# One exponential over two PSUM banks in place of two, in the position attention of a four-stage kernel

## The chip, the cores and the metric

The kernel runs on one core of a Trainium2 chip. The metric is the device time of one execution in microseconds, the median over several runs. Each kernel is also run once under the hardware profiler, and the rows below come from that execution.

## What is computed

A batch of 16 sequences of 512 tokens with 256 features goes through four residual layers, each behind a layernorm: a spectral mix with a small attention, a mixture of 8 experts, position attention, and the same mixture again. The change lies in position attention:

```python
qkv = x @ W_in + b_in                      # x: 16 x 512 x 256, 16 heads of 16
scores = einsum('bhqd,bhkd->bhqk', q, k) / sqrt(16)
attn = softmax(scores + bias, axis=-1)     # bias from rel_emb, 512 x 512 a head
out = einsum('bhqk,bhkd->bhqd', attn, v)
return out @ W_out + b_out
```

## The kernel before

Each engine has its instructions written out in order by hand, with semaphores between them. Position attention (`position_attention`) goes through 16 batches; each has 32 **slots**, numbered t = 0 to 31. A slot handles two heads (e = 0 and 1) for one tile of 128 rows. What an engine does in slot t is written in its function `slot(b, kind, t)`.

In a slot, TensorE does in this order:
- `score` (L1554): scores of 128 queries by 512 keys for both heads, which VectorE reads (L1412) to find each query's greatest score. The two heads' matmuls use different rows of the array and run side by side.
- `score_T` (L1567, L1574): the scores again, transposed (128 keys by 512 queries), with that maximum subtracted by extra rows of the product, and 8 small products that add the bias. This lags 13 slots behind `score`. ScalarE takes their exponential (L1295) with a scale from a column, and writes `probsT` in SBUF.
- in every odd slot, with few exceptions at the ends, `weigh` (L1591): values by exponentials, for one of 4 tiles of keys. It uses exponentials that are at least three slots old.
- in the slots named in the table `USES`: projections and turns through one shared bank `misc` (L1519, L1529, L1540, L1628). In most even slots there is one projection and no `weigh`. Once in 8 slots the output of 4 heads is turned (L1606) and VectorE scales it (L1435, L1443).

The eight PSUM banks are: three for `score` (`s_ps`), three for `score_T` (`t_ps`), one for the output (`o_ps`), one for `misc`. Both sets of three are shared out by one rule:

```python
def bank(ps, e, t):
    return ps[0] if e == 0 else ps[1 + t % 2]
```

So head 0 always has the first bank, and head 1 alternates between the two others. Before `score_T` of transposed slot V (V counts them over all batches), TensorE waits for `exp_done` to be 2V - 1 or more. This is the first exponential of the slot before: it frees the first bank, and the second exponential of that slot may still run, since the second head now writes the other bank.

ScalarE also moves other results out of PSUM: L1301 (the output, once in 8 slots), L1270 and L1309 (turned rows), L1279 and L1283 (queries and keys). Its order against the exponentials is fixed. At the end of the stage, kind `"end"`, the last 13 transposed slots run with no new `score`.

Of the kernel before, what the change touches and what calls it, by code (L numbers as in the profile page):

```python
# [5 lines left out]
F32 = mybir.dt.float32  # L6
# [5 lines left out]
ACT = mybir.ActivationFunctionType  # L12
# [3 lines left out]
P = 128  # L16
# [11 lines left out]
def need(eng, s, value):  # L28

    if not (isinstance(value, int) and value <= 0):  # L30
        eng.wait_ge(s, value)
# [870 lines left out]
def position_attention(nc, C):  # L902

    D, S, B, H = C.D, C.S, C.B, C.H
# [6 lines left out]
    GROUP = SLOTS // (H // HG)  # L911
# [11 lines left out]
    with ExitStack() as ctx:  # L923
        def sb(name, shape, dt=F32):
            return ctx.enter_context(nc.sbuf_tensor(f"b_{name}", shape, dt))

        def sem(name):
            return ctx.enter_context(nc.semaphore(f"b_{name}"))

        s_ps = [ctx.enter_context(nc.psum_tensor(f"b_s_ps{n}", [P, S], F32)) for n in range(3)]  # L930
        t_ps = [ctx.enter_context(nc.psum_tensor(f"b_t_ps{n}", [P, S], F32)) for n in range(3)]
        o_ps = ctx.enter_context(nc.psum_tensor("b_o_ps", [P, S], F32))
        misc = ctx.enter_context(nc.psum_tensor("b_misc", [P, S], F32))

# [7 lines left out]
        probsT = sb("probsT", [P, QT, HG, S])  # L942
# [17 lines left out]
        s_unscale = sb("s_unscale", [P, 1])  # L960
# [54 lines left out]
        t_done = sem("t_done")  # L1015
        exp_done = sem("exp_done")
# [67 lines left out]
        def batch_of(b, kind, i):  # L1084

            return b if kind == "start" or i >= 2 else b + 1
# [13 lines left out]
        def bank(ps, e, t):  # L1100

            return ps[0] if e == 0 else ps[1 + t % 2]

        with nc.Block() as block:
# [160 lines left out]
            @block.scalar  # L1265
            def _(act):
                def take_xT(b, kind, k):
                    act.wait_ge(misc_done, uses_before(b, kind, f"xT{k}") + 1)
                    need(act, rows_split, 2 * turns_before(b, kind, f"xT{k}"))
                    act.activation(turned32[:, k, :], misc[:, :], ACT.Copy).then_inc(misc_free, 1)  # L1270

                def take_qk(b, kind, i):

                    nb = batch_of(b, kind, i)
                    side, m = i % 2, i // 2
                    act.wait_ge(misc_done, uses_before(b, kind, f"qk{i}") + 1)
                    need(act, split_step, 2 * (nb * 4 + i - 1))
                    if side == 0:
                        act.activation(proj[:, 0, :].rearrange("p (b a) -> p a b", a=A)[:, ::-1, :],  # L1279
                                       misc[:, :].rearrange("p (a b) -> p a b", a=A), ACT.Identity,  # L1280
                                       bias=b_cols[:, 0, m:m + 1], scale=qk_take[:, 0:1]).then_inc(misc_free, 1)
                    else:
                        act.activation(proj[:, 1, :], misc[:, :], ACT.Identity,  # L1283
                                       bias=b_cols[:, 1, m:m + 1], scale=qk_take[:, 1:2]).then_inc(misc_free, 1)

                def slot(b, kind, t):
                    if lags(kind, t, SCORE_T):
                        v = (t - SCORE_T) % SLOTS
                        V = b * SLOTS + (t - SCORE_T)
                        kt, hp = v % GROUP // 2, v % 2  # L1290
                        if hp == 0:
                            need(act, pv_done, b * (SLOTS // 2) + ((t - SCORE_T) // 2 - 3))
                        for e in range(2):
                            act.wait_ge(t_done, V * 2 + e + 1)
                            act.activation(probsT[:, kt, 2 * hp + e, :], bank(t_ps, e, t)[:, :], ACT.Exp,  # L1295
                                           scale=s_unscale[:, 0:1]).then_inc(exp_done, 1)
                    if of_group(kind, t, WEIGH[-1]):
                        n = b * 4 + (t - WEIGH[-1]) // GROUP
                        act.wait_ge(pv_done, n * 4 + 4)
                        need(act, o_turned, n)  # L1300
                        act.activation(o_sb[:, :], o_ps[:, :], ACT.Copy).then_inc(o_taken, 1)  # L1301
                    for k in range(2):
                        if taken_in(kind, t, f"xT{k}"):
                            take_xT(b, kind, k)
                        if taken_in(kind, t, f"oT{k}"):

                            act.wait_ge(misc_done, uses_before(b, kind, f"oT{k}") + 1)
                            need(act, rows_split, 2 * turns_before(b, kind, f"oT{k}"))
                            act.activation(turned32[:, k, :].rearrange("p (a b) -> p b a", a=A)[:, :, ::-1],  # L1309
                                           misc[:, :].rearrange("p (b a) -> p b a", a=A), ACT.Copy,  # L1310
                                           scale=v_take[:, 0:1]).then_inc(misc_free, 1)
                    for i in range(4):
                        if taken_in(kind, t, f"qk{i}"):
                            take_qk(b, kind, i)

                take_xT(0, "start", 0)
                take_xT(0, "start", 1)
                act.wait_ge(scale_step, ROWS_SCALED)
                for w, hi, lo, at in W_PARTS:
                    act.activation(hi, w, ACT.Copy, scale=split_scale[:, at:at + 1]).then_inc(w_hi_ready, 1)  # L1320
                act.wait_ge(scale_step, TAKES_SCALED)
                for i in range(2):
                    take_qk(0, "start", i)
                act.wait_ge(ext_turned, 2)
                act.wait_ge(scale_step, ALL_SCALED)
                for n, (lo, hi) in enumerate(((0, S), (S, TABLE))):
                    act.activation(table[:, lo:hi], t_ps[n][:, 0:hi - lo], ACT.Copy,
                                   scale=b_scale[:, 0:1]).then_inc(table_hi, 1)
                all_batches(act, slot)

            @block.vector
# [179 lines left out]
            def _(pe):  # L1511
# [45 lines left out]
                def score_T(b, t):  # L1557

                    v = (t - SCORE_T) % SLOTS
                    V = b * SLOTS + (t - SCORE_T)  # L1560
                    g, kt, hp = v // GROUP, v % GROUP // 2, v % 2
                    if v % GROUP == 0:
                        pe.wait_ge(max_in[g], MAX_READ * (b + (1 if t >= SCORE_T else 0)))
                    need(pe, exp_done, V * 2 - 1)
                    for e in range(2):
                        rows = slice(HALF * e, HALF * e + R_END)
                        pe.matmul(bank(t_ps, e, t)[:, :], stacks[1][rows, g, hp, kt * P:(kt + 1) * P], stacks[0][rows, g, hp, :],  # L1567
                                  start=True, stop=False)
                    for c in range(4):
                        for e in range(2):  # L1570
                            h = HG * g + 2 * hp + e
                            rows, cols = slice(HALF * e, HALF * (e + 1)), slice(32 * c, 32 * (c + 1))
                            at, width = 8 * kt + 2 * c + S - A * (h + 1), A * (h + 1)
                            ins = pe.matmul(bank(t_ps, e, t)[cols, 0:width], eye2[rows, :], table[rows, at:at + width],  # L1574
                                            start=False, stop=True, tile_position=(HALF * e, 32 * c))
                            if c == 3:
                                ins.then_inc(t_done, 1)

                def weigh(b, kind, t, kt):

                    g = group_of(t, WEIGH[kt])
                    n = b * 4 + (t - WEIGH[kt]) // GROUP
                    pe.wait_ge(exp_done, n * (2 * GROUP) + 4 * (kt + 1))
                    if kt == 0:
                        need(pe, o_scaled, n)
                    if g == 0 and kt % 2 == 0:

                        pe.wait_ge(misc_free, uses_before(b, kind, f"v{kt // 2}") + 1)
                    for h in range(HG):
                        at = (g * HG + h) * (HD + 1)  # L1590
                        ins = pe.matmul(o_ps[32 * h:32 * (h + 1), :], v_sb[:, kt, at:at + 32], probsT[:, kt, h, :],  # L1591
                                        start=(kt == 0), stop=(kt == QT - 1), tile_position=(0, 32 * h))
                    ins.then_inc(pv_done, 1)
# [674 lines left out]
```

## Time and profile before

| what | us |
|---|---|
| median of three runs | 2390.89 (2390.13 to 2392.83) |
| the profiled execution | 2389.6 |
| its span, first to last instruction | 2387.8 |
| busy in the span: TensorE, VectorE, ScalarE, GpSimd | 2115.9, 1828.7, 1281.0, 785.8 |
| position attention's slots, from the first L1554 | 936 to 1955 |

PE is TensorE's matmuls, PEld its weight loads, DVE VectorE, ACT ScalarE, POOL GpSimd, SPq the queue of DMA issues. An engine's busy time says how much of the span it works, and not whether it sets the end: that is read from who waits for whom in a stage. Matmuls of a pair that run side by side are counted once. Names of buffers stand without their numbers (`b_t_ps` for all three banks).

### The profile page before, as it was taken

How to read it: one execution, taken by the hardware profiler on the slowest of the kernel's cores; microseconds unless marked ns; L12 is line 12 of the kernel's file. 1: busy time of each engine (PE TensorE's matmuls, PEld its weight loads, DVE VectorE, ACT ScalarE, POOL GpSimd, SP SyncE). 2: the span in 40 equal slices, each digit the busy share in tenths (PEclk: the TensorE clock that was granted, in tenths of full speed). 3: DMA queues.
4: the chain of work that ended last, by engine and by line, in shares of the span. 5: the costliest groups of instructions: out<-in, count | busy, mean ns of one | idle time of the engine just before them, and what ended most of it. 6: DMA issues, size and time to landing. Idle time of an engine off the chain costs nothing. (4 is left out here: it accounts for less than half of the span.)

```text
span 2387.8 us, 50588 instructions
## 1 busy us (share of the span) xinstructions
PE 2115.9 (89%) x15981; PEld 988.4 (41%) x15981; DVE 1828.7 (77%) x5653; ACT 1281.0 (54%) x2639; POOL 785.8 (33%) x830
## 2 busy tenths in 40 slices
PE   5699899759999983999999999999999965999998
PEld 4588457624444430233333333333333322444443
DVE  6699345478888865788888888888888836888886
ACT  6655245323333321677777777777777752333332
POOL 3444112113443433233333333333332211343443
PEclk7799999979999995899999999999999996999999
DMA  7000000120000000111111111111111100000000
GB/s 219 1 0 0 1 1 2 38 103 0 0 0 0 0 2 27 47 47 47 42 47 47 46 43 44 46 41 44 46 47 42 47 23 16 27 18 26 18 26 27
DMA packets 87275, 77.41 MB, mean 32 GB/s; under 512 B 32574, under 2 KB 77470, under 8 KB 86446
## 3 DMA queue, kind: packets, MB, share of 16 engines
q1 hardware_dynamic: 87094, 75.13, 10.8%
q8 instruction: 97, 1.59, 0.3%
q14 instruction: 84, 0.69, 0.1%
HBM read 49.34 MB, written 25.73 MB: 31 GB/s over the span
## 5 line engine op out<-in xcount | busy, mean ns | idle before, releaser
L1412 DVE CUSTOM_DVE_ANT_0 b_biased<-b_s_ps,b_bias_tab 128x512 bf16<-128x512 f32 x1024 | 665.5, 687 | 166.8 <-PE b_s_ps L1554 146.1
L1295 ACT ACTIVATE b_probsT<-b_t_ps,b_s_unscale 128x512 f32<-128x512 f32 x1024 | 648.0, 686 | 221.0 <-PE b_t_ps L1574 216.2
L1860 ACT ACTIVATE part_f<-experts__f,gscaled_f 128x256 f32<-128x256 f32 x512 | 215.0, 471 | 426.6 <-PE experts__f L2111 426.6
L2111 PE MATMUL experts__f<-w_hi_f,xT_hi_f 128*128 128x512 f16 x1024 | 391.8, 383 | 0.0
L2111 PE MATMUL experts__f<-w_lo_f,xT_hi_f 128*128 128x512 f16 x1024 | 390.5, 381 | 0.0
L2111 PE MATMUL experts__f<-w_hi_f,xT_lo_f 128*128 128x512 f16 x1024 | 390.2, 381 | 0.0
L1815 POOL TENSOR_TENSOR pair_f<-part_f 128x512 f32<-128x512 f32 x128 | 166.5, 1301 | 439.2 <-ACT part_f L1860 439.2
L1591 PE MATMUL b_o_ps<-b_probsT,b_v_sb 128*32 128x512 f32 x2048 | 275.4, 609 | 30.4 <-DVE b_o_tok L1443 27.1
L1973 DVE SCALAR_TENSOR_TENSOR acc_f<-experts__f,gscaled_f,acc_f 128x256 f32<-128x256 f32 x384 | 185.8, 484 | 73.2 <-PE experts__f L2111 60.5
L1554 PE MATMUL b_s_ps<-b_k_stacks,b_q_stacks 48*128 48x512 f16 x1024 | 204.1, 395 | 31.7 <-DMA b_k_stacks<-b_probsT 19.1
L1567 PE MATMUL b_t_ps<-b_q_stacks,b_k_stacks 52*128 52x512 f16 x1024 | 197.5, 382 | 9.2 <-ACT b_probsT L1295 7.4
L1222 POOL TENSOR_TENSOR b_parts<-b_xn,b_zero 128x512 f16<-128x512 f32 x64 | 68.0, 1063 | 410.1 <-ACT b_xn L1279 339.0
L1554 PEld LDWEIGHTS b_s_ps<-b_k_stacks,b_q_stacks 48*128 48x128 f16 x1024 | 49.3, 93 | 279.8 <-DVE b_q_max L1412 194.2
L1574 PE MATMUL b_t_ps<-b_table,b_eye 64*32 64x32 f16 (+7 forms) x4096 | 162.8, 288 | 0.0
L2111 PEld LDWEIGHTS experts__f<-w_hi_f,xT_lo_f 128*128 128x128 f16 x1024 | 100.6, 98 | 122.5 <-issue 2.8
L2111 PEld LDWEIGHTS experts__f<-w_hi_f,xT_hi_f 128*128 128x128 f16 x1024 | 100.2, 98 | 116.0 <-issue 2.6
L2111 PEld LDWEIGHTS experts__f<-w_lo_f,xT_hi_f 128*128 128x128 f16 x1024 | 100.7, 98 | 96.4 <-issue 2.2
L1574 PEld LDWEIGHTS b_t_ps<-b_table,b_eye 64*32 64x32 f16 x4096 | 57.4, 89 | 191.0 <-issue 191.0
L1907 DVE TENSOR_SCALAR xn_f<-xres,mv_f,rstd_f 128x256 f32 (+1 forms) x128 | 87.7, 744 | 20.8 <-POOL rstd_f L1809 20.8
L1212 POOL TENSOR_TENSOR b_xT_hi<-b_turned,b_zero 128x512 f16<-128x512 f32 x32 | 33.3, 1040 | 205.9 <-ACT b_turned L1270 199.0
L386 POOL TENSOR_TENSOR h_filt<-h_filt,h_product 128x224 f32<-128x224 f32 x96 | 73.7, 768 | 77.7 <-ACT h_product L402 65.9
L1818 POOL TENSOR_TENSOR rest_f<-pair_f 128x256 f32<-128x256 f32 x128 | 93.4, 730 | 14.7
(246 smaller groups left out, 3637.1 us busy)
## 6 DMA issues: line engine op xcount, KB each, us to landing
b_q_stacks<-b_q_parts SPq DMA_DIRECT2D x384, 32.0 KB, 1.8
b_k_stacks<-b_k_parts SPq DMA_DIRECT2D x384, 32.0 KB, 1.8
xres<-in_x_dram SPq DMA_DIRECT2D x16, 512.0 KB, 4.2
b_q_parts<-b_parts SPq DMA_DIRECT2D x32, 256.0 KB, 2.0
b_k_parts<-b_parts SPq DMA_DIRECT2D x32, 256.0 KB, 2.0
out_dram<-xres SPq DMA_DIRECT2D x16, 512.0 KB, 2.9
b_bias_tab<-b_ext SPq DMA_DIRECT2D x1, 4352.0 KB, 12.5
w_f<-in_few_dram SPq DMA_DIRECT2D x2, 2048.0 KB
```

The source lines that it names most:

```text
L1295: act.activation(probsT[:, kt, 2 * hp + e, :], bank(t_ps, e, t)[:, :], ACT.Exp, scale=s_unscale[:, 0:1]).then_inc(exp_done, 1)
L1412: dve.tensor_tensor_reduce(out=biased[:, t % 2, e, :], in0=bank(s_ps, e, t)[:, :], in1=bias_tab[:, window * S:(window + 1) * S], scale=1.0 ...
L1554: pe.matmul(bank(s_ps, e, t)[:, :], stacks[0][rows, g, hp, qt * P:(qt + 1) * P], stacks[1][rows, g, hp, :], start=True, stop=True).then_in ...
L1567: pe.matmul(bank(t_ps, e, t)[:, :], stacks[1][rows, g, hp, kt * P:(kt + 1) * P], stacks[0][rows, g, hp, :], start=True, stop=False)
L1574: ins = pe.matmul(bank(t_ps, e, t)[cols, 0:width], eye2[rows, :], table[rows, at:at + width], start=False, stop=True, tile_position=(HALF ...
L1591: ins = pe.matmul(o_ps[32 * h:32 * (h + 1), :], v_sb[:, kt, at:at + 32], probsT[:, kt, h, :], start=(kt == 0), stop=(kt == QT - 1), tile_p ...
L1815: pool.tensor_tensor(pair[:, b, :, :], part[:, b, 0:2, :], part[:, b, 2:4, :], ALU.add).then_inc(pair_ready, 1)
L1818: pool.tensor_tensor(rest[:, b, :], pair[:, b, 0, :], pair[:, b, 1, :], ALU.add).then_inc(rest_ready, 1)
L1860: act.activation(part[:, j % 2, e - 4, :], main[n][:, h * D:(h + 1) * D], ACT.Copy, scale=gscaled[:, par, j, e:e + 1]).then_inc(scalar_fre ...
L1907: dve.tensor_scalar(xn[:, j, :], xres[:, bass.ds(G * TG + j, 1), :].rearrange("p a d -> p (a d)"), mv[:, j, 0:1], rstd[:, j:j + 1], ALU.su ...
L1973: dve.scalar_tensor_tensor(acc[:, j, :], main[n][:, h * D:(h + 1) * D], gscaled[:, par, j, e:e + 1], acc[:, j, :] if e else x_tile, ALU.mu ...
L2111: ins = pe.matmul(main[n][:, :], xs[:, par, j, k, :], ws[:, k, n * 512:(n + 1) * 512], start=(m == 0), stop=(m == 3 * KD - 1))
```

## The change

The three banks for `score_T` become one PSUM tensor of three banks, at the same place. ScalarE's two exponentials of a slot become one instruction that reads 2 x 512 columns: banks 0 and 1, or 0 and 2 by a step of two banks. It writes the two neighbouring tiles of `probsT` that were written before. It waits for both heads' scores, and `exp_done` goes up once a slot. TensorE's two waits on it are counted anew: `score_T` waits for all exponentials of the slot before, `weigh` for the same slots as before.

```diff
-        t_ps = [ctx.enter_context(nc.psum_tensor(f"b_t_ps{n}", [P, S], F32)) for n in range(3)]
+        t_banks = ctx.enter_context(nc.psum_tensor("b_t_ps", [P, 3, S], F32))
+        t_ps = [t_banks[:, n, :] for n in range(3)]
...
                         if hp == 0:
                             need(act, pv_done, b * (SLOTS // 2) + ((t - SCORE_T) // 2 - 3))
-                        for e in range(2):
-                            act.wait_ge(t_done, V * 2 + e + 1)
-                            act.activation(probsT[:, kt, 2 * hp + e, :], bank(t_ps, e, t)[:, :], ACT.Exp,
-                                           scale=s_unscale[:, 0:1]).then_inc(exp_done, 1)
+                        act.wait_ge(t_done, V * 2 + 2)
+                        act.activation(probsT[:, kt, 2 * hp:2 * hp + 2, :], t_banks[:, 0:2 + t % 2:1 + t % 2, :], ACT.Exp,
+                                       scale=s_unscale[:, 0:1]).then_inc(exp_done, 1)
...
-                    need(pe, exp_done, V * 2 - 1)
+                    need(pe, exp_done, V)
...
-                    pe.wait_ge(exp_done, n * (2 * GROUP) + 4 * (kt + 1))
+                    pe.wait_ge(exp_done, n * GROUP + 2 * (kt + 1))
```

ScalarE's order before, in one batch, between the exponentials of slots around t = 3 (L1279 takes the projected queries from `misc`; `b_pv_done` says that `weigh` has read the tile that is written anew):

```order
L1279 ACTIVATE b_xn<-b_misc,b_b_cols,b_qk_take 128x32x16 [waits b_split_step,b_misc_done]
L1295 ACTIVATE b_probsT<-b_t_ps,b_s_unscale 128x512 [waits b_t_done,b_pv_done]
L1295 ACTIVATE b_probsT<-b_t_ps,b_s_unscale 128x512 [waits b_t_done]
L1309 ACTIVATE b_turned<-b_misc,b_v_take 128x16x32 [waits b_rows_split,b_misc_done]
L1295 ACTIVATE b_probsT<-b_t_ps,b_s_unscale 128x512 [waits b_t_done] x2
L1295 ACTIVATE b_probsT<-b_t_ps,b_s_unscale 128x512 [waits b_t_done,b_pv_done]
L1295 ACTIVATE b_probsT<-b_t_ps,b_s_unscale 128x512 [waits b_t_done]
L1301 ACTIVATE b_o_sb<-b_o_ps 128x512 [waits b_o_turned,b_pv_done]
```

And ScalarE's order in the changed kernel, around the exponentials of slots 8 and 9 (L1284 and L1271 are L1283 and L1270 of before, one line further down):

```order
L1284 ACTIVATE b_xn<-b_misc,b_b_cols,b_qk_take 128x512 [waits b_split_step,b_misc_done]
L1295 ACTIVATE b_probsT<-b_t_ps,b_s_unscale 128x1024 [waits b_t_done,b_pv_done]
L1301 ACTIVATE b_o_sb<-b_o_ps 128x512 [waits b_o_turned,b_pv_done]
L1309 ACTIVATE b_turned<-b_misc,b_v_take 128x16x32 [waits b_rows_split,b_misc_done]
L1295 ACTIVATE b_probsT<-b_t_ps,b_s_unscale 128x1024 [waits b_t_done]
```

Two rows of 512 columns became one of 1024 with the same waits together; nothing else moved against it. TensorE's order in a pair of short slots, the same before and after but for the value waited for (`b_eye` times `b_table` are the bias products):

```order
L1554 MATMUL b_s_ps<-b_k_stacks,b_q_stacks 128x512 [waits b_max_done]
L1554 MATMUL b_s_ps<-b_k_stacks,b_q_stacks 128x512
L1567 MATMUL b_t_ps<-b_q_stacks,b_k_stacks 128x512 [waits b_exp_done]
L1567 MATMUL b_t_ps<-b_q_stacks,b_k_stacks 128x512
L1574 MATMUL b_t_ps<-b_table,b_eye 32x416
L1574 MATMUL b_t_ps<-b_table,b_eye 32x448
...
L1591 MATMUL b_o_ps<-b_probsT,b_v_sb 32x512 [waits b_exp_done]
L1591 MATMUL b_o_ps<-b_probsT,b_v_sb 32x512 x3
```

What stands behind L1567 on TensorE waits with it.

## Rows read from the trace of the kernel before

**Rows 1.** The page: the span, and the costliest groups of instructions, ScalarE's exponentials.

```profile
span 2387.8 us, 50588 instructions
...
L1295 ACT ACTIVATE b_probsT<-b_t_ps,b_s_unscale 128x512 f32<-128x512 f32 x1024 | 648.0, 686 | 221.0 <-PE b_t_ps L1574 216.2
```

**Rows 2.** Busy time by window: PE, PEld, DVE, ACT, POOL, granted clock, DMA.

```profile
962.00:1900.00 938.00, 886.03 (x9242) 302.08 (x9242) 773.92 (x2458) 726.85 (x1144) 313.76 (x281) 0.99 0.17 45
1900.00:1955.00 55.00, 45.81 (x512) 15.31 (x508) 27.20 (x86) 40.93 (x66) 4.41 (x4) 1.00 0.04 8
```

**Rows 3.** Timeline: L1567 of t = 13, and 32 slots later.

```profile
1396.34 0.38 PE L1567 MATMUL b_t_ps<-b_q_stacks,b_k_stacks 52*128 52x512 f16 x2
...
1458.23 0.38 PE L1567 MATMUL b_t_ps<-b_q_stacks,b_k_stacks 52*128 52x512 f16 x2
```

**Rows 4.** Timeline (start, length), slots t = 14 and 15.

```profile
1398.62 0.38 PE L1567 MATMUL b_t_ps<-b_q_stacks,b_k_stacks 52*128 52x512 f16 x2
...
1399.24 1.27 ACT L1295 ACTIVATE b_probsT<-b_t_ps,b_s_unscale 128x512 f32<-128x512 f32 x2
...
1399.98 0.10 PEld L1567 LDWEIGHTS b_t_ps<-b_q_stacks,b_k_stacks 52*128 52x128 f16 x2
1400.14 0.38 PE L1567 MATMUL b_t_ps<-b_q_stacks,b_k_stacks 52*128 52x512 f16 x2
...
1400.60 1.07 PE L1591 MATMUL b_o_ps<-b_probsT,b_v_sb 128*32 128x512 f32 x8
1400.79 1.27 ACT L1295 ACTIVATE b_probsT<-b_t_ps,b_s_unscale 128x512 f32<-128x512 f32 x2 [0.28 <-PE b_t_ps L1574]
...
1401.82 0.38 PE L1567 MATMUL b_t_ps<-b_q_stacks,b_k_stacks 52*128 52x512 f16 x2
```

**Rows 5.** Timeline, four further starts of L1567 (t = 27 to 30), with two exponentials.

```profile
1423.39 0.38 PE L1567 MATMUL b_t_ps<-b_q_stacks,b_k_stacks 52*128 52x512 f16 x2
...
1424.10 1.27 ACT L1295 ACTIVATE b_probsT<-b_t_ps,b_s_unscale 128x512 f32<-128x512 f32 x2 [0.30 <-PE b_t_ps L1574]
...
1425.13 0.38 PE L1567 MATMUL b_t_ps<-b_q_stacks,b_k_stacks 52*128 52x512 f16 x2
...
1425.80 1.27 ACT L1295 ACTIVATE b_probsT<-b_t_ps,b_s_unscale 128x512 f32<-128x512 f32 x2 [0.44 <-PE b_t_ps L1574]
...
1426.66 0.38 PE L1567 MATMUL b_t_ps<-b_q_stacks,b_k_stacks 52*128 52x512 f16 x2
...
1428.46 0.38 PE L1567 MATMUL b_t_ps<-b_q_stacks,b_k_stacks 52*128 52x512 f16 x2
```

**Rows 6.** ScalarE by form: from PSUM 256 and 512 columns, from SBUF 512 and 1024.

```profile
L1860 ACT ACTIVATE part_f<-experts__f,gscaled_f 128x256 f32<-128x256 f32 x512 | 215.0, 471 | 426.6 <-PE experts__f L2111 426.6
...
L1870 ACT ACTIVATE w_hi_f<-w_f,scale_f 128x1024 f16<-128x1024 f32 x8 | 8.5, 1136 | 26.6 <-DVE scale_f L2012 26.6
...
L1320 ACT ACTIVATE b_w_in_hi<-b_w_in,b_split_scale 128x512 f16<-128x512 f32 x3 | 1.9, 709 | 0.0
...
L1327 ACT ACTIVATE b_table<-b_t_ps,b_b_scale 128x512 f16<-128x512 f32 x1 | 0.7, 678 | 0.0
```

**Rows 7.** Timeline of ScalarE where the projected queries are taken.

```profile
1411.51 1.28 ACT L1279 ACTIVATE b_xn<-b_misc,b_b_cols,b_qk_take 128x512 f32<-128x512 f32 x1
1412.57 1.24 ACT L1295 ACTIVATE b_probsT<-b_t_ps,b_s_unscale 128x512 f32<-128x512 f32 x2
```

**Rows 8.** Who waited for whom, 1000 to 1900 us: total, times, longest.

```profile
PE b_o_ps L1591 <- DVE b_o_tok L1443: 27.1, 43, 1.2
```

**Rows 9.** Timeline in the last slots.

```profile
1944.13 0.39 PE L1567 MATMUL b_t_ps<-b_q_stacks,b_k_stacks 52*128 52x512 f16 x2 [0.57 <-ACT b_probsT L1295]
...
1944.95 1.26 ACT L1295 ACTIVATE b_probsT<-b_t_ps,b_s_unscale 128x512 f32<-128x512 f32 x2 [0.30 <-PE b_t_ps L1574]
...
1945.76 0.39 PE L1567 MATMUL b_t_ps<-b_q_stacks,b_k_stacks 52*128 52x512 f16 x2
```

**Rows 10.** Timeline, L1591 after the longest such wait.

```profile
1388.47 1.94 PE L1591 MATMUL b_o_ps<-b_probsT,b_v_sb 128*32 128x512 f32 x8 [1.21 <-DVE b_o_tok L1443]
```

## The prediction

> **What bounds the kernel now.** I read the page first: ScalarE runs 1024 exponentials of 686 ns, 648 us of a 2387.8 us span, and stands idle 221.0 us ahead of them, nearly all of it for the transposed scores of TensorE [rows 1]. So ScalarE is not short of time. Then the windows: in the middle of position attention TensorE is busy 886 of 938 us at a granted clock of 0.99, VectorE 774, ScalarE 727 [rows 2]. 512 slots share this stretch and the 55 us behind it. One batch of 32 slots takes 1458.23 - 1396.34 = 61.9 us [rows 3], or 1.93 us a slot on the mean.
>
> The mean hides two sorts of slot, so I went to the timeline. Read there how one slot hands over to the next [rows 4]. In the slot that begins at 1398.62 (a projection slot, t = 14) the first exponential starts at 1399.24, lasts 0.69 us, and the weights of the next slot's L1567 load at 1399.98, 0.05 us after its end; the matmul follows at 1400.14. Its slot took 1.52 us. The next (t = 15, with a product of weights and values, L1591) goes from 1400.14 to 1401.82, 1.68 us; there the exponential had ended at 1401.48, and TensorE's own queue set the start. In both, the second exponential (1.27 us from the start of the first to the end of the second) is still running when the next slot's matmuls begin: it ends at 1400.51 and 1402.06. That overlap is what the three banks buy: the first bank is freed after 0.69 us, and the second head writes to the other of its two banks.
>
> Not all slots are so short. By the same view, with the starts of L1567 over one batch, 18 of the 32 slots are short: 11 without L1591 (about 1.5 to 1.6 us) and 7 with it (1.7 to 1.85). A further stretch shows both kinds: 1.74, 1.53, 1.80 us [rows 5]. The other 14 take 2.0 us and more, for turns, two projections or waits elsewhere; two of them (t = 3 and 8) wait for ScalarE itself.
>
> **The change, part by part.** *Instructions.* 1024 exponentials of 512 columns become 512 of 1024. No row shows an exponential of 1024. Its cost, from the nearest rows: reading SBUF with a scale from a column, 512 columns take 709 ns and 1024 take 1136, so 427 more; reading PSUM, 256 take 471 and 512 take 678, which makes 414 for 512 more [rows 6]. So 687 + 414 to 427 = 1101 to 1114 ns. I take 1114, after the one row that has 1024 elements. The upper end is that two banks cost as two instructions do, 1.27 us; the lower end is the 1101. The Trainium skill ("ScalarE: Activation LUTs", What ACT_TABLE_LOAD costs) gives a fixed part and a slope from which I estimate 1132 ns; the sum would then be about 5 us larger.
>
> ScalarE so saves 0.16 us a slot, 512 x 0.16 = 80 us of busy time. It is off the path except where ScalarE holds up TensorE: the exponential behind the 1.28 us of L1279, which had to wait until 1412.57 [rows 7].
>
> *The wait.* The first bank is now freed when the whole instruction is done: 1.11 us after its start and not 0.69, 0.43 later. No new wait stands in TensorE's order, but the old one on the exponentials ends later, and everything behind it on TensorE's queue (the bias products, L1591, the projections, the next scores for VectorE) moves with it. Also the start: the instruction waits for the second head's last matmul, some 0.015 us behind the first's.
>
> *The new floor of a slot* is the loop score, exponential, next score: from L1567 to the start of the exponential, + 0.015 + 1.114, + 0.05 to the next L1567.
> - Without L1591: 0.62 + 1.18 = 1.80 against 1.52 now [rows 4], and 0.67 + 1.18 = 1.85 against 1.53 [rows 5]. Over the 11 of a batch it is 0.28 to 0.33: 11 x 0.32 = 3.5 us.
> - With L1591: 0.65 + 1.18 = 1.83 against 1.68, and 0.71 + 1.18 = 1.89 against 1.74: 0.15 each, 7 x 0.15 = 1.0 us.
> - t = 8, where ScalarE starts late as it is: 0.35 us, as much as the others without L1591. At t = 3, behind L1279, the 0.43 is met by the 0.16 saved on the exponential before it, and by TensorE having come later: nothing.
> - The long slots: their floor of 1.8 to 2.0 us lies under what they take. Nothing added.
>
> Gross 4.9 us a batch. *What is given back:* TensorE that comes later finds VectorE readier. In 1000 to 1900 us TensorE waits 27.1 us, 43 times, at L1591 for VectorE's scaled output [rows 8], three times and 1.9 us a batch; a delay of 0.3 us before such a wait vanishes in it. Between nothing and 1.9 I take 0.8: three such waits at 0.3 less one that is short. Net 4.1 us a batch, 16 x 4.1 = 66 us.
>
> *The tail.* In the last 12 slots there are no new scores to make, and the loop is bare: 1.63 us between two L1567, with 0.57 us of waiting ahead of the first [rows 9]. The exponential starts 0.82 after L1567 [rows 9], so the floor is 2.00, about 0.4 more in each, 4.8 us, of which 1.9 is counted already. +3.
>
> VectorE, GpSimd and the DMA queues issue the same as before; the reads of SP wait for finished score slots, and a slot that is 0.13 us longer gives them more room. The two FFN stages and the spectral layer are untouched.
>
> Sum: 66 + 3 = 69 us. 2389.6 (profiled execution: a span of 2387.8 and 1.8 around it) + 69 = 2458.6; the median of the runs is 1.3 above the profiled one, so **2460 us**. Each 10 ns on the exponential is worth 19 floors x 16 x 10 ns = 3 us.
>
> **A rule against the change.** Row first: the next L1567 loads its weights 0.05 us after the first exponential ends, while the second runs [rows 4]. The Trainium skill ("Perfetto Trace Analysis", Matmuls) asks that independent matmul groups rotate through PSUM banks so that ScalarE empties one while the next fills; by it, holding both banks to the end takes the overlap away, as the floor above does. Another ("VectorE: DVE Perf Modes", The TRN2 errata) says that one large instruction pays once what small ones pay each, and would have the 80 us of ScalarE as the gain; that is the first rival.
>
> **The rivals.**
> - *Faster: ScalarE's relief counts.* For it: t = 3 and t = 8 wait for ScalarE, and 2 x 16 x 0.16 = 5 us would come back, 2386 us. It decides only if the first bank is not wanted until 0.43 us later than it is freed now. Against: 0.05 us of slack in rows 4. 0.03.
> - *No change: the delay vanishes in VectorE.* VectorE is busy 774 of 938 us [rows 2] and TensorE often stands behind it. If a short slot's delay were made good in the next long one, all 4.9 us of a batch would be gone: 2391 us. Against: the long slots are full of TensorE's own work (886 of 938 us busy), and the waits that could absorb it come to 1.9 us. 0.05. If those 1.9 us all absorb it, 3.0 net: 2442, inside the forecast.
> - *Two banks cost as two instructions.* The floor rises by another 0.16: 19 x 16 x 0.16 = 48 us, 2508 us. For it: nothing; no row reads two banks. 0.05.
> - *The clock falls.* TensorE will stand idle 0.3 to 0.4 us in 11 slots of 32. After an idle of 1.21 us a product L1591 of 1.07 us took 1.94 [rows 10], at the lower of the two levels, and that slot lost about 1 us. Two such more a batch would be 32 us: 2492. Against: in 1900 to 1955, with TensorE busy 46 of 55 us and waits of 0.57, the clock is 1.00 [rows 2, 9]. 0.06.
> - The forecast, the loop: 0.81, by itself 2440 to 2480.
>
> **How the numbers follow.** The give-back of 0 to 1.9 us a batch makes -17 to +13 us, the exponential's 1101 to 1132 ns -4 to +5. With a little of the rivals at each end: 2436 to 2482. A measurement of this kernel tells about 0.2%, 5 us. Faster 0.03 and a little for what I don't see: 0.04; same 0.05; slower 0.91.
>
> **What the profile of the changed kernel would show.** L1295: 512 times, near 1114 ns, some 570 us busy. The interval of L1567 in the short slots: 1.80 to 2.0 us in both kinds, with the weights of L1567 loaded 0.05 us after the end of each exponential; more and longer waits of TensorE for ScalarE at L1567, one in each of some 300 slots; fewer waits of TensorE for VectorE. One batch: 66 us for 61.9. The granted clock of the stage still 0.98 or above, and the stages around it unchanged. I'm wrong if the exponential of 1024 is far from 1.11 us, if the batch grows by under 2 us though the floor is there (more is given back than TensorE's rows of waits show), or if the short slots stay at 1.52 us.

## The result, and the profile after

The changed kernel takes 2466.7 us (2464.8 to 2468.39, four runs) against 2391.86 us (2390.13 to 2394.79, four runs). The ratio is 1.0311, with a 95% interval of 1.0294 to 1.0329: 3.1% slower, or 75 us where 69 were forecast.

The page after: the span, and the groups that answer to [rows 1], with L1567 beside them.

```profile
span 2466.6 us, 50076 instructions
...
L1295 ACT ACTIVATE b_probsT<-b_t_ps,b_s_unscale 128x1024 f32<-128x1024 f32 x512 | 569.0, 1111 | 358.4 <-PE b_t_ps L1574 357.1
...
L1567 PE MATMUL b_t_ps<-b_q_stacks,b_k_stacks 52*128 52x512 f16 x1024 | 200.0, 386 | 53.2 <-ACT b_probsT L1295 47.7
```

The exponential of 1024 columns takes 1111 ns. ScalarE works 79 us less in this group and stands idle 137 us more before it. TensorE has the same matmuls as before; it now stands idle 53 us in front of its own L1567, 48 of them for ScalarE.

The same places as in [rows 4] and [rows 3], in the timeline after: t = 14 and 15, then the starts of L1567 at t = 13 and 32 slots later.

```profile
1365.89 0.38 PE L1567 MATMUL b_t_ps<-b_q_stacks,b_k_stacks 52*128 52x512 f16 x2
...
1366.55 1.11 ACT L1295 ACTIVATE b_probsT<-b_t_ps,b_s_unscale 128x1024 f32<-128x1024 f32 x1 [0.18 <-PE b_t_ps L1574]
...
1367.71 0.10 PEld L1567 LDWEIGHTS b_t_ps<-b_q_stacks,b_k_stacks 52*128 52x128 f16 x2 [0.44 <-ACT b_probsT L1295]
1367.72 0.39 PE L1567 MATMUL b_t_ps<-b_q_stacks,b_k_stacks 52*128 52x512 f16 x2
...
1368.42 1.11 ACT L1295 ACTIVATE b_probsT<-b_t_ps,b_s_unscale 128x1024 f32<-128x1024 f32 x1 [0.75 <-PE b_t_ps L1574]
...
1369.58 0.10 PEld L1567 LDWEIGHTS b_t_ps<-b_q_stacks,b_k_stacks 52*128 52x128 f16 x2 [0.30 <-ACT b_probsT L1295]
1369.59 0.39 PE L1567 MATMUL b_t_ps<-b_q_stacks,b_k_stacks 52*128 52x512 f16 x2
```

```profile
1363.61 0.39 PE L1567 MATMUL b_t_ps<-b_q_stacks,b_k_stacks 52*128 52x512 f16 x2 [0.27 <-ACT b_probsT L1295]
...
1429.95 0.39 PE L1567 MATMUL b_t_ps<-b_q_stacks,b_k_stacks 52*128 52x512 f16 x2 [0.27 <-ACT b_probsT L1295]
```

Slot t = 14 goes from 1365.89 to 1367.72, 1.83 us for 1.52; t = 15 takes 1.87 for 1.68. In each, the weights of the next L1567 load 0.05 us after the exponential has ended (1366.55 + 1.11 = 1367.66, 1368.42 + 1.11 = 1369.53), and it is the exponential that they wait for. The matmul follows its weights at once (1367.71 and 1367.72), where in [rows 4] it came 0.16 us behind them. A batch takes 66.3 us for 61.9.

Who waited for whom from 1000 to 1900 us, after:

```profile
PEld b_t_ps L1567 <- ACT b_probsT L1295: 88.2, 220, 0.9
...
PE b_t_ps L1567 <- ACT b_probsT L1295: 33.1, 138, 0.6
...
PE b_o_ps L1591 <- DVE b_o_tok L1443: 19.9, 40, 0.8
...
PEld b_o_ps L1606 <- ACT b_o_sb L1301: 0.2, 1, 0.2
```

and before, for three of them (the fourth is [rows 8]):

```profile
PEld b_t_ps L1567 <- ACT b_probsT L1295: 13.8, 30, 0.5
...
PEld b_o_ps L1606 <- ACT b_o_sb L1301: 10.0, 28, 0.6
...
PE b_t_ps L1567 <- ACT b_probsT L1295: 3.2, 15, 0.2
```

The wait of L1567's weights grew from 30 times to 220, that of its matmul from 15 to 138. The 900 us hold 14.5 batches before and 13.6 after. Two other waits shrank, the one for VectorE's scaled output (27.1 to 19.9 us, and the longest from 1.2 to 0.8) and the one for ScalarE's copy of the output: a later TensorE finds both further on. The granted clock of the middle of the stage is 1.00 after, and was 0.99 with three short stretches at the lower level. This is one of them, before (PEclk is the seventh figure behind the window, 0.50 here), and then the middle and the tail after:

```profile
1388.50:1391.90 3.40, 3.40 (x21) 0.46 (x22) 1.81 (x7) 0.15 (x1) 2.24 (x1) 0.50 0.28 90
```

```profile
990.00:2008.00 1018.00, 935.81 (x9409) 320.31 (x9407) 782.26 (x2488) 668.52 (x671) 309.84 (x277) 1.00 0.15 41
2009.00:2016.00 7.00, 5.74 (x46) 0.92 (x44) 0.00 (x0) 3.34 (x3) 0.00 (x0) 0.58 0.00 0
```

### The profile page after: what moved, and what is told of

Same layout as the page of the kernel before. It is cut to its first block and busy times, and to the rows that moved or that the text cites. A ratio compares the mean times of both kernels' runs of the same rounds, so it can differ in the third digit from the quotient of the medians.

```text
span 2466.6 us, 50076 instructions
## 1 busy us (share of the span) xinstructions
PE 2164.9 (88%) x15981; PEld 1006.8 (41%) x15981; DVE 1827.9 (74%) x5653; ACT 1209.1 (49%) x2127; POOL 786.3 (32%) x830
## 5 line engine op out<-in xcount | busy, mean ns | idle before, releaser
L1295 ACT ACTIVATE b_probsT<-b_t_ps,b_s_unscale 128x1024 f32<-128x1024 f32 x512 | 569.0, 1111 | 358.4 <-PE b_t_ps L1574 357.1
L1591 PE MATMUL b_o_ps<-b_probsT,b_v_sb 128*32 128x512 f32 x2048 | 275.0, 608 | 25.6 <-DVE b_o_tok L1443 21.9
L1567 PE MATMUL b_t_ps<-b_q_stacks,b_k_stacks 52*128 52x512 f16 x1024 | 200.0, 386 | 53.2 <-ACT b_probsT L1295 47.7
L1567 PEld LDWEIGHTS b_t_ps<-b_q_stacks,b_k_stacks 52*128 52x128 f16 x1024 | 51.4, 93 | 153.1 <-ACT b_probsT L1295 116.5
```

The lines of the kernel that those rows point to most:

```text
L1295: act.activation(probsT[:, kt, 2 * hp:2 * hp + 2, :], t_banks[:, 0:2 + t % 2:1 + t % 2, :], ACT.Exp, scale=s_unscale[:, 0:1]).then_inc(exp ...
```

## The experiments

The ratio of each is to the kernel before, on the same chip; in microseconds it is that share of 2391. "The wide exponential" is the one over two banks. Where a time per slot is called a median, it is that of the intervals of `score_T` over the batches in the middle of the stage.

### The wait without the wide instruction, and the late start alone

The first keeps the two exponentials and makes `score_T` wait for both:

```diff
-                    need(pe, exp_done, V * 2 - 1)
+                    need(pe, exp_done, V * 2)
```

> The kernel before with its two exponentials, but score_T waits for both exponentials of the slot before (the wait of the changed kernel without the wide instruction). Loop theory (the first bank held to the end of the slot's exponentials is what costs): two instructions hold it 1.27 us where the wide one holds it 1.11, so the short slots should take 1.95 to 2.1 us, and the whole 30 to 40 us more than the changed kernel: 2497 to 2507 us. Rival (the wide instruction itself, its read over two banks or its one late start, costs the time): near the kernel before, 2392 us, within 5.

Measured: 2509.05 us, ratio 1.0493 (1.0477 to 1.0509). That is 118 us above before and 43 above the changed kernel, a little over the 30 to 40 and the 2507 expected. Its t = 26 and 27:

```profile
1337.83 0.39 PE L1567 MATMUL b_t_ps<-b_q_stacks,b_k_stacks 52*128 52x512 f16 x2
1338.51 1.27 ACT L1295 ACTIVATE b_probsT<-b_t_ps,b_s_unscale 128x512 f32<-128x512 f32 x2 [0.74 <-PE b_t_ps L1574]
...
1339.83 0.10 PEld L1567 LDWEIGHTS b_t_ps<-b_q_stacks,b_k_stacks 52*128 52x128 f16 x2 [0.59 <-ACT b_probsT L1295]
```

The two take 1.27 us and the next weights load 0.05 us behind: the floor is 2.00 us. So the wait alone is enough for the loss, without any wide instruction; the wide one, if the wait has to be, is the better of the two by 43 us.

The second makes both exponentials start when both heads' scores are there, and changes nothing else:

```diff
-                            act.wait_ge(t_done, V * 2 + e + 1)
+                            act.wait_ge(t_done, V * 2 + 2)
```

> The kernel before, but both exponentials wait until both heads' scores are done, as the wide one must. Loop theory: the second head's last bias product ends some 0.016 us behind the first's; where the exponential sets the next slot's start (half of the short slots) that is passed on: 0 to 4 us, 2392 to 2396. Rival (the late start is a large part of the loss): 10 us or more.

Measured: 2394.11 us, ratio 1.0016 (1.0007 to 1.0025), about 4 us. The late start is a small part, at the upper end of what was expected, but not in the slots that were named for it. In the short slots without L1591 the exponential starts 0.034 us later, and their median length is what it was to 0.001 us (1.517 at t = 14, 1.533 at t = 26). The delay is passed on where ScalarE is late anyhow, 0.03 us at t = 3 and 0.04 at t = 8. So the first exponential did not set the start of those short slots before; TensorE's own order did.

### The length of the hold

The changed kernel with exponentials over 448 columns of each bank. It leaves out the exponentials of queries 448 to 511, which stand as ones, so its results are not those of the program.

```diff
-... probsT[:, kt, 2 * hp:2 * hp + 2, :], t_banks[:, 0:2 + t % 2:1 + t % 2, :], ACT.Exp,
+... probsT[:, kt, 2 * hp:2 * hp + 2, 0:448], t_banks[:, 0:2 + t % 2:1 + t % 2, 0:448], ACT.Exp,
```

> The changed kernel with exponentials over 2 x 448 of the 512 queries; those of the last 64 queries are left out and stand as ones, written once. The instruction should take 0.107 us less, 1.00 us. Loop theory: the floor of each short slot falls by as much, about 19 x 16 x 0.107 = 32 us: 2430 to 2440. Rival (a fixed cost of the wide instruction or of its wait): 2465, no change.

Measured: 2433.12 us, ratio 1.0177 (1.0159 to 1.0195). ScalarE by form:

```profile
L1297 ACT ACTIVATE b_probsT<-b_t_ps,b_s_unscale 128x896 f32<-128x896 f32 x512 | 514.1, 1004 | 370.0 <-PE b_t_ps L1576 368.8
```

1004 ns for 1111, and 0.0134 x 2391 = 32 us less, as computed. Per nanosecond of hold this is 0.30 us; the step from 1111 ns to the two instructions' 1270 (first experiment) gives 43 / 159 = 0.27. The time follows the hold over the whole range tried.

### Other banks

Three pairs of banks in rotation for `score` and `score_T` together. `score_T` then waits for VectorE's reads of the slot before, `score` for the exponential of two slots before. The edit is against the changed kernel, as are the next ones with the wide exponential in all slots:

```diff
         def bank(T, lag, e):
+            return banks[:, (2 * T + lag) % 3 * 2 + e, :]
...
+                    need(pe, max_done, T * 2 - 4)
+                    need(pe, exp_done, 1 * (T - 14))
...
-                    need(pe, exp_done, V)
+                    need(pe, max_done, 2 * min(b * SLOTS + t, B * SLOTS))
+                    need(pe, exp_done, 1 * (V - 2))
```

> The wide exponential, with the six banks of score and score_T as three pairs in rotation: a slot takes pair after pair, so score_T no longer waits for the exponential of the slot before but for VectorE's two reads of the scores of the slot before, and score waits for the exponential of two slots before. Loop theory: the floor of the short slots becomes VectorE's loop, 0.57 + 1.31 + 0.06 less the 0.21 between score and score_T, 1.72 us, above the 1.52 of the slots without L1591 and below those with it: 15 to 25 us above the kernel before, 2407 to 2417. Rival (the wide instruction itself costs): as the changed kernel, 2460 or more.

Measured: 2400.79 us, ratio 1.0051 (1.0035 to 1.0066): 12 us above before, 62 under the changed kernel with the same wide exponential. Slots t = 26 and 27 of its timeline (L1573 is `score_T`):

```profile
1300.89 0.38 PE L1573 MATMUL b_st_ps<-b_q_stacks,b_k_stacks 52*128 52x512 f16 x2
...
1302.60 0.10 PEld L1573 LDWEIGHTS b_st_ps<-b_q_stacks,b_k_stacks 52*128 52x128 f16 x2 [0.31 <-DVE b_q_max L1416]
...
1304.35 0.38 PE L1573 MATMUL b_st_ps<-b_q_stacks,b_k_stacks 52*128 52x512 f16 x2
```

1.71 us without L1591 (1.72 on the median), set by VectorE, and 1.75 with it, TensorE's own. The floor was computed at 1.72. The time missed the 2407 to 2417 expected, by 6 us on the fast side. The median batch is 1.1 us longer than before, 17.6 us over 16 batches and so inside the 15 to 25; the three stretches of lower clock of the kernel before, some 5 us, are not there in this trace.

The same rotation with the two exponentials:

> The same rotation of three pairs with the two exponentials of the kernel before. Loop theory: neither kind of exponential sets a slot's start here, so the time is that of the rotation with the wide one, within 5 us: 2407 to 2417. If the wide instruction has a price or a gain of its own where no bank waits for it, it is the difference between the two.

Measured: 2410.9 us, ratio 1.0094 (1.0078 to 1.0109). The time is in the range, but the two are not within 5 us of each other: with the wide exponential the rotation is 10 us faster. The median batches differ by 0.19 us, 3 us in all, and this trace has two stretches of lower clock in the middle where the other has none, another 3. The rest is open. That was not expected, and led to the runs on the long slots below.

Four banks for `score_T` in two pairs, two for `score`:

```diff
-            return ps[0] if e == 0 else ps[1 + t % 2]
+            return ps[e] if len(ps) == 2 else ps[t % 2 * 2 + e]
...
-                    need(pe, max_done, T * 2 - 1)
+                    need(pe, max_done, T * 2)
...
-                    need(pe, exp_done, V)
+                    need(pe, exp_done, V - 1)
```

> The wide exponential with four banks for score_T (two pairs, in turn) and two for score. score_T waits for the exponential of two slots before, score for both reads of VectorE of the slot before. Loop theory, carried to the other side: the floor is now VectorE's loop of 0.57 + 1.31 + 0.06 = 1.94 us in all short slots: 90 to 105 us above before, 2482 to 2497. Rival (freeing the exponential's banks is enough): near before, 2392.

Measured: 2481.96 us, ratio 1.0378 (1.036 to 1.0397). At the lower edge of the range. Three starts of L1567, t = 26 to 28, and the wait of `score` for VectorE between them:

```profile
1335.55 0.38 PE L1567 MATMUL b_t_ps<-b_q_stacks,b_k_stacks 52*128 52x512 f16 x2
...
1337.26 0.10 PEld L1554 LDWEIGHTS b_s_ps<-b_k_stacks,b_q_stacks 48*128 48x128 f16 x2 [0.62 <-DVE b_q_max L1412]
...
1337.49 0.38 PE L1567 MATMUL b_t_ps<-b_q_stacks,b_k_stacks 52*128 52x512 f16 x2
...
1339.43 0.38 PE L1567 MATMUL b_t_ps<-b_q_stacks,b_k_stacks 52*128 52x512 f16 x2
```

1.94 us in both kinds of slot, the computed floor of VectorE's loop. The same hold on a bank, moved to another engine, costs in the same way.

### Where ScalarE's relief counts

The kernel before, with the wide exponential only in the long slots:

```diff
+        JOINT = (0, 1, 7, 9, 13, 16, 17, 21, 24, 25, 31)
...
+                        if t in JOINT:
+                            act.wait_ge(t_done, V * 2 + 2)
+                            act.activation(probsT[:, kt, 2 * hp:2 * hp + 2, :], t_banks[:, 0:2 + t % 2:1 + t % 2, :], ACT.Exp,
+                                           scale=s_unscale[:, 0:1]).then_inc(exp_done, 2)
+                        for e in range(0 if t in JOINT else 2):
```

> The kernel before, with the wide exponential only in the eleven long slots (t = 0, 1, 7, 9, 13, 16, 17, 21, 24, 25, 31), where the next score_T comes 0.4 us or more after the first exponential has ended; 176 of 512 slots are wide. Loop theory: no slot start waits for them, so nothing is lost, and little is won since ScalarE is seldom waited for: 2390 to 2393 us, within 0.2% of before. Rival (every wide instruction costs a like share of the 75 us): 176 of 512 would be 26 us.

Measured: 2386.81 us, ratio 0.9974 (0.9964 to 0.9983): 6 us faster than before, more than the 0.2% that was expected as the most. Nothing is lost, as the theory has it, but the kernel gained more than ScalarE's relief was given. Two runs placed it:

> The wide exponential only at t = 7 and t = 21, 32 of 512 slots. With eleven places the kernel became 5 us faster, and the intervals of L1567 shrank behind these two alone: t = 8 from 1.84 to 1.69 us and t = 22 from 2.23 to 2.01, places where ScalarE, behind L1309 and L1279, is late for the next slot. Theory (ScalarE's relief where it is late): the whole gain is here, 4 to 7 us: 2384 to 2388 us. Rival (each wide instruction gives a little): a sixth of it, 1 us.

> The wide exponential at the other nine long slots (t = 0, 1, 9, 13, 16, 17, 24, 25, 31), 144 of 512. Theory: no change, within 2 us of the kernel before. Rival: four or five of the 5 us.

Measured: with t = 7 and 21 alone 2382.8 us, ratio 0.9970 (0.9959 to 0.9982); with the nine others 2393.34 us, ratio 1.0010 (1.0001 to 1.0019). The first is 7 us faster than before, a little more than the 4 to 7 and under the 2384 expected, and the fastest of all kernels that were run; the second is 2 us slower, at the edge of its 2 us. All of the gain is at the two places. Here is t = 22 of the first (L1573 and L1301 are `score_T` and the exponential, L1315 is L1309 of before, L1535 the projection L1529):

```profile
1287.73 1.15 ACT L1315 ACTIVATE b_turned<-b_misc,b_v_take 128x512 f32<-128x512 f32 x1
...
1287.90 0.39 PE L1573 MATMUL b_t_ps<-b_q_stacks,b_k_stacks 52*128 52x512 f16 x2
...
1288.67 1.24 ACT L1301 ACTIVATE b_probsT<-b_t_ps,b_s_unscale 128x512 f32<-128x512 f32 x2
...
1288.93 0.39 PE L1535 MATMUL b_misc<-b_xT_hi,b_w_in_hi 128*128 128x512 f16 x1 [0.41 <-ACT b_turned L1315]
...
1289.91 0.38 PE L1573 MATMUL b_t_ps<-b_q_stacks,b_k_stacks 52*128 52x512 f16 x2
```

and the same slot before:

```profile
1288.36 0.38 PE L1567 MATMUL b_t_ps<-b_q_stacks,b_k_stacks 52*128 52x512 f16 x2
1288.37 1.17 ACT L1309 ACTIVATE b_turned<-b_misc,b_v_take 128x512 f32<-128x512 f32 x1
...
1289.30 1.28 ACT L1295 ACTIVATE b_probsT<-b_t_ps,b_s_unscale 128x512 f32<-128x512 f32 x2
...
1289.59 0.39 PE L1529 MATMUL b_misc<-b_xT_hi,b_w_in_hi 128*128 128x512 f16 x1 [0.62 <-ACT b_turned L1309]
...
1290.58 0.38 PE L1567 MATMUL b_t_ps<-b_q_stacks,b_k_stacks 52*128 52x512 f16 x2
```

ScalarE has come through its queue earlier: against `score_T` its copy out of `misc` starts 0.18 us earlier and the exponential 0.17. It is the copy that counts in this slot. The projection into `misc` waits for it, and starts 1.03 us after `score_T` and not 1.23; the first exponential had been done 0.36 us before the next weights were loaded. The slot takes 2.01 us for 2.22. At t = 8, where the exponential itself is waited for, the medians are 1.69 for 1.84, and t = 21 pays 0.06. (0.21 + 0.15 - 0.06) x 16 = 5 us. The remaining 2 us are not placed; the clock is a candidate, as this kernel's trace has no stretch of lower clock in the middle, before has three and the nine others four, with the slots of the nine as long as before.

### Two reorders that failed

The rotation still had VectorE's floor, because `score_T` stands 0.21 us behind `score`. The first try moves `score_T` to the end of the slot and the exponential to the end of ScalarE's:

```diff
-                    if lags(kind, t, SCORE_T):
-                        score_T(b, t)
                     for kt in range(QT):
...
                             project_qk(b, kind, i, k)
+                    if lags(kind, t, SCORE_T):
+                        score_T(b, t)
```

> The wide exponential, three pairs in rotation, and score_T moved to the end of the slot, behind L1591 and the projections, with the exponential last in ScalarE's slot too. Loop theory: score_T now comes 0.9 us after score, so VectorE's floor falls to about 1.05 us and the exponential's to under 1.5; TensorE's own work should set every short slot, 1.5 and 1.7 us, and ScalarE's relief may show at t = 3 and 8: 2380 to 2395. Rival (what is waited for moves to the projections behind the shared bank or to the output's turn): 2395 to 2430.

Measured: 2459.25 us, ratio 1.0280 (1.0264 to 1.0296). Wrong. Who waited for whom, 1000 to 1900 us (L1597 is `weigh`):

```profile
PE b_o_ps L1597 <- DVE b_o_tok L1447: 47.1, 41, 2.1
```

The time is above the rival's range too. After the edit, `weigh` follows `score` at once in the slots t = 1, 9, 17 and 25, and VectorE's scaled output isn't there yet in three of them. The wait is 47.1 us for the 27.1 of [rows 8], 1.6 us more a batch, where a batch takes some 5 us more. Nine stretches of lower clock between 1000 and 1900 us are some 1 us a batch; the rest of the loss was not taken apart.

The second try leaves those four slots, and all even ones, as they were:

```diff
+                    late = t % 2 == 1 and t % GROUP != 1
```

> The wide exponential with three pairs in rotation, and score_T behind L1591 only in the odd slots other than t = 1, 9, 17, 25 (where L1591 waits for VectorE's scaled output and score_T is what hides that). The rotation alone left a floor of 1.72 us in the slots without L1591, since the score_T after them stood 0.21 us behind score. Loop theory: with 1.07 us of L1591 between the two the floor is gone from most of them and TensorE's work sets them, 1.5 to 1.64 us, about 8 slots a batch at 0.12 us: 15 us less than the rotation with the wide exponential, and 0.1 to 0.5% below the kernel before: 2378 to 2390 us. Rival (the later score_T makes ScalarE or L1591 wait elsewhere, as with the full reorder): 2400 or more.

Measured: 2418.96 us, ratio 1.0118 (1.0102 to 1.0133). Wrong again, and in the rival's range. Two rows of the waits from 1000 to 1900 us (L1615 turns the output, L1305 is ScalarE's copy of it):

```profile
PEld b_o_ps L1615 <- ACT b_o_sb L1305: 49.6, 55, 1.2
...
PE b_o_ps L1615 <- ACT b_o_sb L1305: 37.6, 55, 1.1
```

The copy stands behind the slot's exponential on ScalarE, which now starts later, and the turn waits 37.6 us for it, where before there were 5.4. In the rotation alone these weights waited 6.5 us there and the turn's matmul had no row. The new wait is 2.7 us a batch, and the batch is 1.4 us longer than the rotation's. VectorE's floor is gone but for t = 14 and 30, and the wait has moved one engine on.

The same with the two exponentials:

> The same as the run before it with the two exponentials. The rotation alone was 10 us slower with two than with one. Loop theory: no bank of the exponential binds here, so what is left between the two is ScalarE's own lateness, 0.16 us in two or three places of a batch: 4 to 10 us more than with the wide one. If it is the same time, the 10 us belonged to the rotation's waits.

Measured: 2427.41 us, ratio 1.0152 (1.0139 to 1.0166). 8 us slower than with the wide exponential, inside the 4 to 10 expected. The median batches differ by 0.6 us, 10 us in all, and neither trace has lower clock in the middle.

## Why the prediction was right, and where its sizes were off

- **The mechanism.** The hold on the first bank sets the short slots of the changed kernel: seen in the trace (the next weights 0.05 us after the end of the exponential and the matmul at once behind them; on the median `score_T` starts 0.23 us behind `score` in 30 of the 32 slots before, and 0.39 to 0.74 behind it in 20 of them after), caused by the wait alone (2509 us), growing with its length (448 columns), and gone where the banks are shared out otherwise (2401 us with the same instruction).
- **The handover before.** One step was read wrongly. The prediction took the weights' load 0.05 us after the first exponential as the start of the next slot at t = 14, with 0.05 us of slack. The 0.05 is the handover, and the matmul itself came 0.16 us after its weights (1399.98 and 1400.14), 0.23 behind TensorE's own scores, as in every slot that waits for nothing:

```profile
1399.91 0.39 PE L1554 MATMUL b_s_ps<-b_k_stacks,b_q_stacks 48*128 48x512 f16 x2
```

  So the first exponential could have ended 0.12 to 0.16 us later in the slots without L1591 at no cost, as the run with the late start shows. The forecast did not need this step: it set the new floor against the measured length of the slot, 1.80 against 1.52, in which this slack is contained.
- **The instruction.** 1114 ns taken, 1111 measured. That ScalarE would save 80 us and that most of it is worth nothing was right as well.
- **The floors.** 1.80 and 1.83 forecast at t = 14 and 15, 1.83 and 1.87 measured. The term for the start was too small: I added 0.015 us for the second head's matmul, and the exponential starts 0.035 to 0.045 later after L1567 than before. Four slots a batch (t = 4, 12, 20, 28) take 1.92 to 2.08, some 0.1 above their floor; they come ahead of a new group of heads, where L1567 waits for the group's maxima as well as for the exponential, and its weights load 0.11 us after the exponential and not 0.05. That the two waits make the difference I only argue. So the 11 slots without L1591 pay 4.1 us a batch (medians over the batches) where 3.5 were forecast, and the 7 with it 1.2 for 1.0.
- **t = 8.** 0.35 forecast, 0.14 measured. I left out ScalarE's relief behind L1301 and L1309, which the run with two places showed to be 0.15; the rest of the difference is not placed. This slot takes 1.84 us before, and not the 2.0 and more of the group that the prediction put it in.
- **The give-back.** 0.8 us a batch taken; 1.2 measured by the medians, of which t = 17 and 25 take 0.15 again. The largest is 0.43 at t = 9, where L1591 waited for VectorE, as said; 0.2 to 0.3 each come at t = 16 and 24, where L1606 waited for ScalarE's copy (10.0 us of such waits before, 0.2 after), which I hadn't counted. t = 22 gives 0.17, by ScalarE's relief.
- **A batch.** 4.1 forecast, 4.45 measured (66.3 less 61.9).
- **The tail.** 3 us forecast. The last 64 transposed slots took 131.2 us for 115.8, 15.4 more where two batches are 8.9: 6.5. The last twelve slots took 27.0 us for 19.9, 7.1 more where 4.8 were forecast. Their undisturbed ones take 1.94 to 2.03, by the floor of 2.00; the two longest, 3.81 and 2.67, fall into stretches of lower clock (last section).
- **The rivals.** "Faster, by ScalarE's relief" had 5 us at t = 3 and t = 8. The size was right by luck, as one of the two places was another: the runs found 5 to 7 us, where the short slots aren't touched, at t = 8 and at t = 22. The second lies behind the L1279 of [rows 7], in a slot that the prediction counted as long and left alone; t = 3 gained 0.05 in the changed kernel. The sentence of the Trainium skill that the prediction set beside this rival ("VectorE: DVE Perf Modes", The TRN2 errata) speaks of SBUF's latency; here, reading PSUM, one instruction for two saved 0.16 us of ScalarE's time. "No change" and "two banks cost as two instructions" are excluded by the floor and by 1111 ns. The clock didn't fall in the middle; it did in the tail.

Together: 16 x 4.45 = 71, + 6.5 for the tail, - 5 for the three stretches of low clock that are gone (last section), 73 us in the stage. From the first to the last L1567 it took 987.8 us before and 1061.4 after, 73.6 more. The rest of the 75 is within what two runs of one kernel differ by.

## What to carry to other kernels

Before two reads of a buffer are made one, look at what frees the buffer: the fixed cost that is saved (here 0.16 us of an engine with time to spare) stands against the whole length of the second read, by which the first buffer is held longer (0.43 us). Compute the loop write, read, free, write again, and compare it with the shortest slots and not with the mean. Look at the matmul as well as at its weights, since the weights can be loaded early. Merge only where the next writer is late anyway and the reader has a queue behind it: 2 places of 32 gave 0.3% where all 32 lost 3.1%.

## What the runs showed of the hardware that was not expected

- The length of a wait alone did not tell whether the clock falls. Before, TensorE was at the lower level three times in the middle of the stage, 3.4 us each; the one at 1388.5 began with the product behind the wait of 1.21 us [rows 10]. Batches with such a stretch took 63.4 to 63.6 us and those without 61.9 to 62.1, so each costs some 1.5 us. But the same wait stands in every batch, and twelve of fifteen between 1000 and 1900 us were followed by no such stretch; in the kernel with two wide places none of its fifteen was. The full reorder, with waits of up to 2.1 us, has nine stretches there. The changed kernel, with hundreds of waits of up to 0.9 us, has none from 990 to 2008 us. The first experiment, whose waits in the middle are no longer, has three there, two of them behind a wait of 0.63; in one of these L1591 took 1.93 us and not 1.07:

```profile
1164.17 1.93 PE L1591 MATMUL b_o_ps<-b_probsT,b_v_sb 128*32 128x512 f32 x8 [0.63 <-DVE b_o_tok L1443]
```

  What decides it is open. In the tail after, the lower level follows a wait of 1.35 us, in whose wake L1567 took 0.61 us and not 0.39:

```profile
2008.86 0.39 PE L1567 MATMUL b_t_ps<-b_q_stacks,b_k_stacks 52*128 52x512 f16 x2 [1.35 <-ACT b_probsT L1295]
...
2010.89 0.61 PE L1567 MATMUL b_t_ps<-b_q_stacks,b_k_stacks 52*128 52x512 f16 x2
```

- One instruction over two banks costs the same whether they are neighbours or a bank apart (1111 ns and 1112 on the mean, 256 of each kind; 1072 to 1119 over all), and by the row of 896 columns its slope is 107 / 128 = 0.84 ns a column. The Trainium skill ("ScalarE: Activation LUTs", What ACT_TABLE_LOAD costs) states 0.833 ns an element, which this trace bears out.
